# Perceiver block on one core: the order of values and scores on TensorE, and of the turn on VectorE

## What was changed

On PE the values of the batch before move from behind the fourth product of a half to behind the first; the scores of four groups are split, two groups ahead of the values and two behind. The values no longer wait until the batch's last masking is over. The start of the second half (`inner_ready`) no longer waits for `cd_out`, the K of the step's second batch. On DVE the reciprocal (`inverse`), the output's read-out (`out`) and `turn` stand ahead of `third_sum`, and `combos` 5 and 6 behind `block_11`.

```diff
--- before.py
+++ after.py
@@ -905,25 +905,24 @@
 
                 mask_rows(b1, 1, attend)
                 second_sum(0)
+                inverse(b1, 1, attend)
+                out(b0, 0)
+                turn(b1, 1, attend)
                 third_sum(0)
-                inverse(b1, 1, attend)
                 mask_next()
                 block_11(0)
-                out(b0, 0)
-                turn(b1, 1, attend)
                 block_10(0)
                 block_01(0)
                 combos((3, 4))
                 mask_rows(b2, 0, project)
                 second_sum(1)
+                inverse(b2, 0, project)
+                out(b1, 1)
+                turn(b2, 0, project)
                 third_sum(1)
-                inverse(b2, 0, project)
-                combos((5,))
-                out(b1, 1)
-                combos((6,))
                 quad_split()
-                turn(b2, 0, project)
                 block_11(1)
+                combos((5, 6))
                 quad_bias()
                 block_10(1)
                 quad_out()
@@ -1014,15 +1013,16 @@
 
                     if project:
                         pe.wait_ge(q_in[par], q_count())
+
                         pe.wait_ge(m1_out, p * 4 + 2)
-                        pe.wait_ge(cd_out, p * 4 + 2)
                         pe.wait_ge(bd_out, p * 4 + 2)
                     if attend:
                         pe.wait_ge(masked, b1 * 4 + 4)
                         pe.wait_ge(o_done, b1)
 
-                def scores(k, h):
-                    for j in range(HG):
+                def scores(k, h, these):
+
+                    for j in these:
                         r = slice(j * DK, (j + 1) * DK)
                         for g in range(C):
                             i = pe.matmul(ps[g * S:(g + 1) * S, SC[j], 0:KEYS], qt[r, k, g, h * S:(h + 1) * S],
@@ -1032,9 +1032,6 @@
                 def values(h):
                     b = b1 if h else b0
                     pe.wait_ge(pt_in, (b + 1) * MOVED)
-
-                    if h == 0 or project:
-                        pe.wait_ge(masked, b * 4 + 8)
                     for g in range(C):
                         for kc in range(2):
                             for j in range(HG):
@@ -1060,21 +1057,19 @@
 
                 product(0, 0, outer_ready)
                 if attend:
-                    scores(1 - par, 1)
-                for n in range(1, 4):
-                    product(0, n)
-                if attend:
+                    scores(1 - par, 1, (0, 1))
                     values(0)
-                for n in range(4, NP):
+                    scores(1 - par, 1, (2, 3))
+                for n in range(1, NP):
                     product(0, n)
                 product(1, 0, inner_ready)
                 if project:
-                    scores(par, 0)
-                for n in range(1, 4):
-                    product(1, n)
+                    scores(par, 0, (0, 1))
                 if attend:
                     values(1)
-                for n in range(4, NP - 1):
+                if project:
+                    scores(par, 0, (2, 3))
+                for n in range(1, NP - 1):
                     product(1, n)
                 if attend and par == 0:
                     out_projection()
```

## The program it belongs to

```python
q = split_heads(layernorm(x) @ Wq + bq)      # 16 heads of 32
k = split_heads(ctx @ Wk + bk)               # 128 batches x 257 keys
v = split_heads(ctx @ Wv + bv)
scores = einsum('bhqd,bhkd->bhqk', q, k) / sqrt(32)
scores = where(mask == 0, -1e9, scores)
p = softmax(scores)
x = x + einsum('bhqk,bhkd->bhqd', p, v) @ Wo + bo
```

## The kernel as it stood

| | us |
|---|---|
| median of 3 runs | 2362.39 (2361.9 to 2362.83) |
| the profiled execution, its time and its span | 2364.27 and 2362.6 |
| PE busy / DVE busy / ACT busy, share of the span | 97% / 71% / 55% |
| PE busy in 600 to 1200 us (cross-attention), granted clock | 596.12 of 600, 1.00 |
| a half with the output projection, scores to scores (1008.58 to 1023.54) | 14.96 |
| PE's weight load held ahead of the first scores of a step (1008.26), no releaser shown | 0.28 |
| PE waiting for the DMAs of `b_pt`, 1000 to 1266 us | none listed |

### One profiled run, no edit

The page is one execution under the profiler, slowest core; times in us unless marked ns, Lnnn a source line. Parts: engine busy times, 40 slices in busy tenths (PEclk is TensorE's granted clock), DMA queues, the critical chain, the costliest instruction groups (busy, mean ns, idle before and its releaser), DMA issues. The chain is left out here.

```text
span 2362.6 us, 75074 instructions
## 1 busy us (share of the span) xinstructions
PE 2288.4 (97%) x28192; PEld 2023.2 (86%) x28192; DVE 1670.6 (71%) x4736; ACT 1300.2 (55%) x3163; POOL 649.0 (27%) x490
## 2 busy tenths in 40 slices
PE   6999999999999999999999999999976999999998
PEld 5889999999999999999999999999975787878786
DVE  7757777777777777777777677777774776676656
ACT  3456666666666666666666666666644323333331
POOL 0024334334334333333333433433412100011110
PEclk9999999999999999999999999999998999999999
DMA  5444444444444444544544544444443011111101
GB/s 183 161 132 151 159 144 144 155 152 142 160 149 138 160 151 141 160 152 135 160 149 139 163 151 135 155 152 144 151 161 114 19 54 55 43 41 40 44 27 54
DMA packets 172940, 296.62 MB, mean 126 GB/s; under 512 B 20436, under 2 KB 102356, under 8 KB 172884
## 3 DMA queue, kind: packets, MB, share of 16 engines
q1 hardware_dynamic: 172884, 295.85, 38.7%
HBM read 203.50 MB, written 92.27 MB: 125 GB/s over the span
## 5 line engine op out<-in xcount | busy, mean ns | idle before, releaser
L175 POOL TENSOR_TENSOR split_lo<-raw,split_hi 128x512 fp32r<-128x512 f32 x256 | 326.5, 1296 | 1130.6 <-DVE raw L159 1130.4
L707 ACT ACTIVATE b_sm<-b_sm,b_rinv 128x256 f32<-128x256 f32 x512 | 218.7, 499 | 177.0 <-DVE b_rinv L788 177.0
L996 PE MATMUL b_ps<-wv_hi,split_hi 128*128 128x256 f32 x1024 | 297.7, 291 | 0.0
L996 PE MATMUL b_ps<-split_hi,wk_hi 128*128 128x256 f32 x1024 | 293.4, 286 | 3.1 <-DVE b_kt L939 3.1
L996 PE MATMUL b_ps<-wv_hi,split_lo 128*128 128x256 f32 x1024 | 291.8, 285 | 4.6
L699 ACT ACTIVATE b_sm<-b_sm,b_low 128x257 f32<-128x257 f32 x512 | 255.0, 500 | 73.2 <-DVE b_low L774 73.1
L996 PE MATMUL b_ps<-split_hi,wk_lo 128*128 128x256 f32 x1024 | 288.8, 282 | 0.0
L996 PE MATMUL b_ps<-wv_lo,split_hi 128*128 128x256 f32 x1024 | 287.5, 281 | 0.0
L996 PE MATMUL b_ps<-split_lo,wk_hi 128*128 128x256 f32 x1024 | 286.7, 280 | 0.0
L175 POOL TENSOR_TENSOR split_lo_rest<-sums,split_hi_rest 128x512 fp32r<-128x512 f32 x192 | 259.8, 1381 | 22.2 <-ACT split_hi_rest L166 22.2
L774 DVE CUSTOM_DVE_ANT_0 b_sm<-b_ps,b_mask 128x257 f32<-128x257 f32 x512 | 189.9, 421 | 83.1 <-issue 83.1
(11 more groups left out here) (198 smaller groups left out, 5845.2 us busy)
## 6 DMA issues: line engine op xcount, KB each, us to landing
raw<-ctx_dram SPq DMA_DIRECT2D x128, 514.0 KB, 4.6
p_scratch<-b_turned SPq DMA_DIRECT2D x128, 512.0 KB, 2.6
b_pt<-p_scratch SPq DMA_DIRECT2D x512, 128.0 KB, 2.9
b_mask_raw<-mask_dram SPq DMA_DIRECT2D x256, 64.2 KB, 2.3
a_x<-x_dram SPq DMA_DIRECT2D x8, 1024.0 KB, 5.2
b_qt<-q_scratch SPq DMA_DIRECT2D x64, 128.0 KB, 2.1
b_x<-x_dram SPq DMA_DIRECT2D x32, 256.0 KB, 4.8
x_scratch<-b_x SPq DMA_DIRECT2D x32, 256.0 KB, 5.3
```

The lines of the kernel that those rows point to most:

```text
L175: pool.tensor_tensor(w["x_lo"][par][i], w["x_sum"][i], w["x_hi"][par][i].bitcast(F32), ALU.subtract).then_inc(w["x_lo_done"], 1)
L707: act.activation(sm[:, h, g, 0:NK], sm[:, h, g, 0:NK], ACT.Copy, scale=rinv[:, h, g:g + 1]).then_inc(norm_done, 1)
L996: last = pe.matmul(bank(i)[:, a, :], one[:, d, rows], two[:, d, :], start=(n < 4 and (a, d, k) == (0, 0, 0)), stop=((a, d, k) == (1, 1, 2) ...
```

## A guess before measuring

TensorE was taken to set the cross-attention's pace, with the probabilities' chain now lengthening three of four halves from 11.97 to 12.8 us. That adds 2.5 us per two steps, 80 us over 32 pairs: 2442 us, between 2395 and 2480.

## Measured

Change in run time: +6.6%.

The changed kernel takes 2518.9 us (median of 4 runs, 2517.84 to 2520.97) against 2362.61 us before: a ratio of 1.066, 95% interval 1.0643 to 1.068, or 156 us more. The prediction said slower, 2442 us, with 2395 to 2480 as its range; the time lies 39 us above that range.

A forecast was written before the change was run, and what follows sets the result against it.

The forecast's parts named there:

- The wait for the probabilities sets the half: Cross-attention on TensorE: values wait for b_pt's loads, so three of four halves take 12.8 instead of 11.97 us.
- The loop from values to values takes 12.8 us.: Cross-attention: from V, the values' start, through second sum, normalisation, turn and DMA, next values start no earlier than V + 12.8.
- The granted clock: TensorE's clock during the cross-attention; the prediction named no change of it and gave it no size.
- The half with the projection stays near 15 us.: Cross-attention, the half with the output projection: it has time enough for the loads and stays near 15 us.
- Removing the wait for the second K only lengthens the other wait.: Cross-attention on TensorE: the 0.28 us a step freed by dropping this wait only lengthens the wait for b_pt.
- The way to a faster kernel: Cross-attention: if the chain closes within TensorE's pace, 0.28 us a step and 0.2 a half give 2319 us; faster 0.10.

## Review

### Why the prediction had the direction and the cause but not the size

The main cause of the 156 us is a wait that did not exist before. The change moves the values of a batch behind the first product of a half instead of the fourth. They need the transposed probabilities of the half before, and the way there (mask, exponential, second sum, normalisation, turn, one DMA to DRAM, four DMAs back) takes 13.3 to 13.4 us from values to values. TensorE's own half, measured with the values on a fixed matrix, takes 12.0 to 12.6 (14.9 with the projection). Before, the same loads had arrived in time everywhere but at the start of the stage (9.5 us); now TensorE waits 97 times, 120 us in all. With the values on a fixed matrix, which needs no load, and the rest of the change in place the kernel took 2387.2 us: the wait and what follows from it are 132 us of the 156. Of these the longer halves are 110 us and the lower clock, an estimate, 22. The other 24 us stay without the wait.

- *The wait for the probabilities sets the half* (the prediction's main step). This held. With TensorE's order put back and the rest of the change kept the kernel took 2331.6 us; with VectorE's order put back and TensorE's kept, so that the turn ends later, 2932.7 us in one run.
- *The loop from values to values takes 12.8 us.* This step failed: it takes 13.3 to 13.4, and three halves of four became 1.4 us longer instead of 0.83. Counted from the start of the values, the prediction had the second sum at 3.0 us, the turn's end at 5.9 and the next values at 12.8; in the trace they stand at 3.20, 6.20 and 13.31. The first 0.2 us is in the scores: the last two of four score groups were put at half of 0.72 us, and they take 0.59 up to the next product. Another 0.1 comes up to the turn's end. At the end, the time from the first issue of the four loads to the values is 1031.18 - 1026.75 = 4.43 us and not the 4.2 of the fourth issue and a median landing. Over 32 pairs of steps two steps that take 54.95 us at full clock instead of 50.84 are 132 us; the prediction had 80. (These 132 us are another sum than those above: the 110 of the longer halves, and 22 by which a pair stays longer without the wait, 51.52 against 50.84.)
- *The granted clock* was no term of the sum at all, and this failed too. The mean clock in the middle of the cross-attention is 0.97, and 1.00 in the kernel before and in the one whose values need no load. Each stretch at 1.2 GHz there began at the end of a wait of 1.2 to 2.0 us for the loads or shortly behind it, though most such waits brought none. What two steps at full clock don't explain of the 156 us is 156 - 132 = 24 us, an estimate of this term. The trace bears it out: from 219.45 to 1892.51 us thirty pairs of steps took 55.77 us each on average, 0.82 above 54.95, some 26 us over 32. By "HAM oscillation — how this bites in real kernels" in the Trainium skill's page TensorE: Matmul & The Clock Gate, waits for DMA between bursts of matmuls throttle the array again and again. The trace agrees in kind, but the waits in the page's example are longer, about 3 to 5 us; here 1.2 to 2.0 us came ahead of the lower clock.
- *The half with the projection stays near 15 us.* This held at full clock: 14.89 us, without a wait for the loads.
- *Removing the wait for the second K only lengthens the other wait.* This held as far as it can be seen: with TensorE's order put back the half that held this wait is 0.26 us shorter, some 17 us over 64 steps, and in the changed kernel nothing of it shows. No run removes this wait alone.
- *The way to a faster kernel* (if the loop closed in time, one change of matmul shape fewer would win 0.2 us a half). This would not have come with the split even without the wait: with the values on a fixed matrix the kernel was still 24 us slower than before. The split saves no change of shape. A half had four before (products, scores, products, values, products) and has four now (products, scores, values, scores, products). An estimate of 16 of the 24 us is a new wait of a product for GpSimd's `split_lo`, half a microsecond in one half of four; the kernel before lists none. The fixed matrix with the scores in one piece behind the values, which has three changes, took 2323.5 us, 64 us less, so values and scores side by side do save time, if the scores stay whole and the probabilities are there. The page TensorEngine Tiling (Array Packing) of the Trainium skill says under "Key Properties" that a change of the tiling mode drains the engine. Beside the whole form the split adds such a change, and 0.5 us a half was its price with that of the half-filled groups; no run separates the two.

### What to carry to other kernels

Before a consumer is moved ahead on the engine that sets the pace, follow its operand once round the loop, from use to use, and compare the sum with that engine's own period: what counts is whether the slack in the old place is larger than the move, not whether a wait is listed there. In the kernel before the fourth load landed near 1038.2 us (an estimate: issued 1.3 us behind 1034.02, landing 2.9 later) and its values started at 1040.66. So the slack was some 2.4 us, and the values moved up by 4.5, from 5.1 us behind the first score to 0.6. Small matmuls that run side by side on parts of the array need not get cheaper when a run of them is divided: here sixteen cost 0.59 us and thirty-two 0.65. And waits on the pacing engine are paid twice when its granted clock falls after them (some 24 us of 156 here), so a forecast with repeated waits needs a term for it.

### What the runs showed of the hardware that was not expected

Sixteen score matmuls take 0.59 us up to the next instruction's start where thirty-two take 0.65. The groups sit on different 32-row strips of the array and write to different banks, and with two groups half of the strips are empty. That this is the reason is not shown by a run.

A subtraction of two SBUF operands on VectorE took 1.67 us in the kernel before and 0.69 in the changed one, with the same shape. Before, it ran beside GpSimd's subtraction; now GpSimd starts later. With VectorE's order put back the two run side by side again, and the median of its 32 durations is again 1.66 us; in the kernels where they don't meet it is 0.69. The timelines of both engines, first before, then after:

```profile
1015.67 1.33 POOL L175 TENSOR_TENSOR split_lo<-raw,split_hi 128x512 fp32r<-128x512 f32 x1 [14.72 <-DVE raw L159]
...
1015.89 1.67 DVE L896 TENSOR_TENSOR b_ot_lo<-b_ot,b_ot_hi 128x512 fp32r<-128x512 f32 x1
```

```profile
1051.67 0.69 DVE L896 TENSOR_TENSOR b_ot_lo<-b_ot,b_ot_hi 128x512 fp32r<-128x512 f32 x1
...
1054.32 1.60 POOL L175 TENSOR_TENSOR split_lo<-raw,split_hi 128x512 fp32r<-128x512 f32 x1 [18.75 <-ACT split_hi_rest L166]
```

The section "Two Vector instructions with no wait between them" of the Trainium skill's page VectorE: DVE Perf Modes calls the second SBUF read interface, through which VectorE reads the second of two SBUF operands, shared with GpSimd; the two durations agree with that. The projection waits for this subtraction, so its shorter time is one part of the 0.41 us that the half with the projection won once TensorE's order was put back: TensorE's listed wait for it fell from 6.5 us (31 times) to 1.6 (once).
